# A Mamba block with a mixture of experts: loads, clearing, roots and the place of A rearranged

## What was changed

- The loads are issued in the order: x of the first batch, `win`, the parameters, x of the second batch, the other small weights, the other 14 batches; the shared expert's weights (`wsu`, `wsd`) behind the clearing.
- `x_rows` is cleared in two passes: rows 0 to 511 of each expert, and then rows 512 to 767. The first scatter waits for the first pass, the scatters of batch 2 for the second.
- The waits for constants and small weights stand ahead of round 1 instead of round 0.
- `dt` itself, and not `dt * A`, is summed by TensorE; A is multiplied in where the sum is read.
- The roots of two norms are `exp(-0.5 * ln(v))` on ScalarE instead of a power on GpSimd.
- `LATE` 7 to 6, `PACE` 10 to 11, `EARLY` 13 to 11. Six semaphores `a_dec0` to `a_dec5` become one.

```diff
-LATE = 7
-PACE = 10
+LATE = 6
+PACE = 11
-EARLY = 13
+EARLY = 11
...
# sync
             sp.dma_start(x_all[:, 0:TPB * DM]...).then_inc(ld_x0, 16)
+            sp.dma_start(win[:], T["win"]).then_inc(ld_w, 16)
+            sp.dma_start(hpar[:], ...).then_inc(ld_par, 16)
+            sp.dma_start(alogT[:], T["alogT"]).then_inc(ld_par, 16)
+            sp.dma_start(convp[:], T["convp"]).then_inc(ld_par, 16)
+            sp.dma_start(x_all[:, TPB * DM:2 * TPB * DM]...).then_inc(ld_x1, 16)
...
+            sp.dma_start(x_all[:, 2 * TPB * DM:]...).then_inc(ld_x2, 16)
+            sp.wait_ge(const_pool, 3)
+            for at, j0, j1, done in ((0, 0, WIDE, st_x), (WR, WIDE, CAPT, st_far)):
+                for e in range(NE):
+                    first = 1 + e * CAP + at
+                    sp.dma_start(x_rows[first:first + (j1 - j0) * P].rearrange("(p j) c -> p j c", p=P),
+                                 blank[:, j0:j1]).then_inc(done, 16)
...
# gpsimd
+            def first_factors(b):
+                need(pool, "a_nr", b)
+                pool.tensor_tensor(a_nb[:], a_nm[:], a_rs[:], ALU.mult).then_inc(S["a_nb"], 1)
...
                 scatter_slots(n, 0)
                 b = batch(n, 0)
-                if b is not None:
-                    need(pool, "a_nm", b)
-                    pool.tensor_tensor(a_rs[:], a_ve[:], neghalf[:], ALU.pow).then_inc(S["a_nr"], 1)
-                    need(pool, "a_nr", b, 1)
-                    pool.tensor_tensor(a_nb[:], a_nm[:], a_rs[:], ALU.mult).then_inc(S["a_nr"], 1)
+                if b:
+                    first_factors(b)
...
-                    need(pool, "a_hm", b)
-                    pool.tensor_tensor(h_rst[:], h_ve[:], neghalf[:], ALU.pow).then_inc(S["a_hr"], 1)
-                    need(pool, "a_hr", b, 1)
-                    pool.tensor_tensor(h_nb[:], h_nm[:], h_rst[:], ALU.mult).then_inc(S["a_hr"], 1)
...
                 scatter_slots(n, 3)
+                b = batch(n, 3)
+                if b is not None:
+                    need(pool, "a_hr", b)
+                    pool.tensor_tensor(h_nb[:], h_nm[:], h_rst[:], ALU.mult).then_inc(S["a_hb"], 1)
...
# tensor
-            pe.wait_ge(const_pool, 7)
+            pe.wait_ge(const_pool, 4)
             pe.wait_ge(ld_w, 16)
-            pe.wait_ge(ld_small, 96)
-            pe.wait_ge(const_dve, 1 + XT)
...
             for n in range(21):
+                if n == 1:
+                    pe.wait_ge(const_pool, 9)
+                    pe.wait_ge(ld_small, 64)
+                    pe.wait_ge(const_dve, 2 + XT)
                 mamba(n)
...
# scalar, after the last tap of the convolution
+                b = batch(n, 0)
+                if b is not None:
+                    need(act, "a_nm", b)
+                    f(a_ln[:], a_ve[:], ACT.Ln).then_inc(S["a_nr"], 1)
+                    need(act, "a_nr", b, 1)
+                    f(a_rs[:], a_ln[:], ACT.Exp, scale=-0.5).then_inc(S["a_nr"], 1)
...
# vector
-                    v.tensor_tensor(bias[:]..., ldt[b % 2][:]..., bank[3][:, 0:TPB * NH], ALU.subtract)
+                    v.tensor_tensor(scaled, sums, negA..., ALU.mult).then_inc(S["a_bias"], 1)
+                    need(dve, "a_bias", b, 1)
+                    v.tensor_tensor(bias[:], ldt[b % 2][:], scaled, ALU.subtract).then_inc(S["a_bias"], 1)
...
-                    v.scalar_tensor_tensor(out=dt[:], in0=dtx[:], scalar=0.0, in1=dtl[:], op0=ALU.max, op1=ALU.add)
-                    v.tensor_tensor(dA3[b % 2][:, :, :, 0:NH], dt..., negA..., ALU.mult)
+                    for t in range(TPB):
+                        v.scalar_tensor_tensor(out=dt3[b % 2][:, t, :, 0:NH], in0=dtx..., scalar=0.0, in1=dtl...,
+                                               op0=ALU.max, op1=ALU.add).then_inc(S["a_dt3"], 1)
```

More of the change, by code:

```diff
@@ L111, in build @@
         S = {name: sem(name) for name in ROUND}
-        ld_x0, ld_x1, ld_w, ld_small, ld_c = (sem("ld_" + n) for n in "x0 x1 w small c".split())
+        st_far = sem("st_far")
+        ld_x0, ld_x1, ld_x2, ld_w, ld_par, ld_small, ld_c = (sem("ld_" + n) for n in "x0 x1 x2 w par small c".split())
         st_x, st_y = sem("st_x"), pair("st_y")
@@ L171, in build @@
         a_st, a_mv, a_ve, a_rs = sa("a_st", [P, TPB, 6]), sa("a_mv", [P, TPB, 2]), sa("a_ve", [P, TPB]), sa("a_rs", [P, TPB])
-        a_nm, a_nb, h_nm, h_nb = (sa(n, [P, TPB]) for n in "a_nm a_nb h_nm h_nb".split())
+        a_nm, a_nb, h_nm, h_nb, a_ln, h_ln = (sa(n, [P, TPB]) for n in "a_nm a_nb h_nm h_nb a_ln h_ln".split())
         xn = sa("xn", [P, TPB, DM])
@@ L175, in build @@
         zs = [sa(f"zs{i}", [P, XT, SEQ]) for i in range(2)]
-        dtx, dta, dte, dtl, dt = (sa(n, [P, TPB, NH]) for n in "dtx dta dte dtl dt".split())
+        dtx, dta, dte, dtl = (sa(n, [P, TPB, NH]) for n in "dtx dta dte dtl".split())
         ldt = [sa(f"ldt{i}", [P, TPB, NH]) for i in range(2)]
-        dA3 = [sa(f"dA3{i}", [P, TPB, 3, LANE]) for i in range(2)]
+        dt3 = [sa(f"dt3{i}", [P, TPB, 3, LANE]) for i in range(2)]
         pick = sa("pick", [3 * LANE, NH, P], BF16)
         parts = sa("parts", [3 * LANE, SEQ], BF16)
-        parts_r = sa("parts_r", [3 * LANE, SEQ])
+        alogT, expT, negT = (sa(n, [3 * LANE, 1]) for n in ("alogT", "expT", "negT"))
         Gm = sa("Gm", [P, SEQ + P])
@@ L372, in _ @@
             sp.dma_start(wg[:], T["wg"]).then_inc(ld_small, 16)
[L373 to L381, removed]
+            sp.dma_start(x_all[:, 2 * TPB * DM:].rearrange("p (t d) -> p t d", d=DM),
+                         T["x"][2 * SEQ:].rearrange("(t p) d -> p t d", p=P)).then_inc(ld_x2, 16)
+            sp.wait_ge(const_pool, 3)
[4 more added lines that the diff above has]
+                                 blank[:, j0:j1]).then_inc(done, 16)
             for q in range(2):
@@ L417, in load_tail @@
                 sp.sem_inc(tick_sp, 1)
+            sp.dma_start(wsu[:], T["wsu"]).then_inc(ld_c, 16)
+            sp.dma_start(wsd[:], T["wsd"]).then_inc(ld_c, 16)
             sp.wait_ge(st_x, NE * 16)
+            sp.wait_ge(st_far, NE * 16)
             for q in range(2):
@@ L484, in _ @@
             start(pool, "gpsimd")
+            def first_factors(b):
+                need(pool, "a_nr", b)
+                pool.tensor_tensor(a_nb[:], a_nm[:], a_rs[:], ALU.mult).then_inc(S["a_nb"], 1)
+            pool.memset(ident[:], 0.0)
+            pool.memset(neghalf[:], -0.5).then_inc(const_pool, 1)
             pool.memset(blank[:, :, 0:TOK], 0.0)
@@ L489, in _ @@
             pool.memset(we1[1][:], 0.0).then_inc(const_pool, 1)
-            pool.memset(ident[:], 0.0)
+            pool.wait_ge(const_pool, 3)
+            pool.affine_select(out=ident[:], in_=ident[:], compare_op=ALU.not_equal, fill=1.0, base=0,
+                               pattern=[[-1, P]], channel_multiplier=1).then_inc(const_pool, 1)
             pool.memset(cnt_i[:, NE:], 0)
             pool.memset(ones[:], 1.0)
-            pool.memset(neghalf[:], -0.5)
             pool.memset(base16[:], 0.0)
@@ L496, in _ @@
             pool.memset(lg[:, :, NE:], NONE)
+            for i in range(2):
+                pool.memset(dt3[i][:], 0.0)
+            first_factors(0)
             pool.memset(mask4[:], 0.0)
             pool.memset(pick[:], 0.0)
-            for i in range(2):
-                pool.memset(dA3[i][:], 0.0)
             pool.memset(ones16[:], 1.0).then_inc(const_pool, 1)
-            pool.wait_ge(const_pool, 3)
-            pool.affine_select(out=ident[:], in_=ident[:], compare_op=ALU.not_equal, fill=1.0, base=0,
-                               pattern=[[-1, P]], channel_multiplier=1)
+            pool.wait_ge(const_pool, 5)
             pool.affine_select(out=tri[:], in_=ones[:], compare_op=ALU.is_ge, fill=0.0, base=0,
@@ L514, in _ @@
             for i in range(3):
-                pool.wait_ge(const_pool, 3 + i)
+                pool.wait_ge(const_pool, 5 + i)
                 pool.affine_select(out=pick[:], in_=pick[:], compare_op=ALU.not_equal, fill=1.0, base=-i * LANE,
@@ L535, in scatter @@
                     pool.wait_ge(st_x, NE * 16)
+                if q == WR // SEQ * 12:
+                    pool.wait_ge(st_far, NE * 16)
                 if k == 0:
@@ L793, in mamba @@
                     need(pe, "a_conv0", b + 1)
-                    cum_to_first(1, bank[7]).then_inc(S["a_dec1_ps"], 1)
+                    cum_to_first(1, bank[7]).then_inc(S["a_dec_ps"], 1)
                 b = batch(n, 3)
@@ L822, in mamba @@
                     need(pe, "a_top", b)
+                    need(pe, "a_plA", b - 1)
                     need(pe, "a_exp5", b + 3)
@@ L863, in mamba @@
                     need(pe, "a_yd1", b - 1)
-                    need(pe, "a_dA", b)
-                    sums = [dA3[b % 2][:, t].rearrange("p r l -> p (r l)")[:, 0:PR] for t in range(TPB)]
+                    need(pe, "a_dt3", b)
+                    sums = [dt3[b % 2][:, t].rearrange("p r l -> p (r l)")[:, 0:PR] for t in range(TPB)]
```

(79 more changed lines are left out.)

36 lines of the change are left out of this document (12 added, 24 removed).

## What the kernel has to compute

```python
x = x + layernorm(mamba(layernorm(x)))       # state space layer: 8 heads, 512 inner, state 128
x = x + layernorm(moe(layernorm(x)))         # 64 experts, top 6 of 64, and one shared expert

# in mamba, per batch
dt  = softplus(proj_dt + dt_bias)            # 256 tokens x 8 heads
A   = -exp(A_log)                            # 8 numbers
dA  = dt * A                                 # its running sum gives the decays exp(cum_l - cum_s)

# in moe: the rows of every expert are gathered in a buffer of CAP = 768 rows, the unused ones zero
buf = zeros((64, CAP, 256)).at[expert, place].add(x[token])
y   = (silu(buf @ wg) * (buf @ wu)) @ wd     # weighted, added to the tokens; the shared expert is added too
```

## Baseline

| what | value |
|---|---|
| median of 3 runs (lowest to highest) | 1186.1 us (1185.93 to 1192.44) |
| profiled execution, its own time | 1180.47 us |
| its span | 1178.8 us |
| TensorE matmul busy in the span | 1047.4 us (89%) |
| GpSimd busy in the span | 771.5 us (65%) |
| busy in 260 to 280 us: TensorE, VectorE, ScalarE, GpSimd | 18.95, 18.29, 16.21, 16.93 us of 20 |
| waits for GpSimd's `a_nb` on ScalarE, 234 to 380 us | 14.4 us in 6 waits |
| first shared unit after the experts | 1102.68 us |

### Profiler output for the unedited kernel

The page is one execution under the profiler, slowest core; times in us unless marked ns, Lnnn a source line. Parts: engine busy times, 40 slices in busy tenths (PEclk is TensorE's granted clock), DMA queues, the critical chain, the costliest instruction groups (busy, mean ns, idle before and its releaser), DMA issues.

```text
span 1178.8 us, 22321 instructions
## 1 busy us (share of the span) xinstructions
PE 1047.4 (89%) x5681; PEld 798.5 (68%) x5698; DVE 642.7 (55%) x1829; ACT 552.7 (47%) x1196; POOL 771.5 (65%) x698
## 2 busy tenths in 40 slices
PE   4899999999999789994999999999998999999820
PEld 3788888887878677784667666667575667666620
DVE  2789999999999843211333344333333343343287
ACT  2888888878878634321232333233232233333132
POOL 4244446888888787775263877665565685776576
PEclk9999999999999898997999999999999999999875
DMA  9999999411112123333586999898797999997555
GB/s 330 414 414 414 415 412 326 163 68 68 69 62 74 68 90 118 129 129 136 148 178 167 204 217 228 186 218 192 163 207 159 203 215 211 196 213 151 98 185 195
DMA packets 136419, 230.86 MB, mean 196 GB/s; under 512 B 14880, under 2 KB 113312, under 8 KB 136224
## 3 DMA queue, kind: packets, MB, share of 16 engines
q1 hardware_dynamic: 94528, 168.88, 42.7%
q0 software_dynamic: 41824, 61.21, 26.3%
HBM read 91.58 MB, written 138.44 MB: 195 GB/s over the span
## 4 chain that ended last, share of the span: by engine, by line
PE 46%; issue 2%; DVE 2%; POOL 2%; ACT 1%; DMA 1%; DVEq 0%; ACTq 0%; POOLq 0%; SPq 0%
PE bank L680 28%; PE bank L972 8%; PE bank L977 6%; PE bank L683 5%; POOL x_rows L539 1%; POOL c_rs L666 1%; ACT cn L1281 0%; DVE c_st L1313 0%; DVE cacc L1594 0%; DVE fin L1603 0%; DMA xg<-x_rows 0%; DMA x_rows<-hx,slot_i 0%; DVE c_nm L1321 0%; DMA out<-fin 0%; DVE xgT L1536 0%
## 5 line engine op out<-in xcount | busy, mean ns | idle before, releaser
L623 POOL DMA_INDIRECT y_rows<-eo,rowid x220 | 341.0, 1550 | 205.2 <-issue 98.1
L680 PE MATMUL bank<-xgT,we_all 128*128 128x384 f32 (+1 forms) x1104 | 300.1, 427 | 4.0 <-DVE xgT L1536 2.6
L680 PEld LDWEIGHTS bank<-xgT,we_all 128*128 128x128 f32 x1104 | 177.6, 189 | 94.1 <-issue 8.1
L539 POOL DMA_INDIRECT x_rows<-hx,slot_i x192 | 199.9, 1041 | 58.6 <-issue 53.9
L680 PE MATMUL bank<-xT,win 128*128 128x256 f32 x640 | 151.4, 384 | 0.0
L1545 DVE TENSOR_TENSOR hid<-sg,bank 128x512 f32<-128x512 f32 x64 | 44.0, 688 | 176.1 <-PE bank L680 176.1
L680 PEld LDWEIGHTS bank<-xT,win 128*128 128x128 f32 x640 | 118.3, 193 | 14.3
L1337 DVE SCALAR_TENSOR_TENSOR acc<-bank,convp,acc 128x253 f32<-128x253 f32 (+2 forms) x288 | 116.1, 472 | 5.7 <-ACT acc L1108 5.6
L1256 ACT ACTIVATE eo<-bank,wrow 128x256 f32<-128x256 f32 x128 | 53.6, 470 | 135.8 <-PE bank L977 121.4
L972 PE MATMUL bank<-we_all,hid 128*128 128x256 f32 x440 | 106.7, 382 | 2.1 <-DVE eo L1566 2.1
L972 PEld LDWEIGHTS bank<-we_all,hid 128*128 128x128 f32 x440 | 84.1, 191 | 28.4 <-issue 2.5
(11 more groups left out here) (199 smaller groups left out, 1812.9 us busy)
## 6 DMA issues: line engine op xcount, KB each, us to landing
x_rows<-we_all SPq DMA_DIRECT2D x64, 963.0 KB, 24.7
xg<-x_rows SPq DMA_DIRECT2D x64, 481.5 KB, 3.9
we_all<-in_we SPq DMA_DIRECT2D x64, 368.0 KB, 4.3
y_rows<-we_all SPq DMA_DIRECT2D x2, 4864.0 KB, 46.2
we_all<-in_we SPq DMA_DIRECT2D x64, 128.0 KB
yb<-y_rows SPq DMA_DIRECT2D x32, 256.0 KB, 3.1
we<-in_we SPq DMA_DIRECT2D x128, 48.0 KB
xg<-x_rows SPq DMA_DIRECT2D x28, 160.5 KB, 4.1
```

Of the source, the lines that this page charges most:

```text
L539: pool.indirect_dma_start(x_rows, bass.IndirectOffsetOnAxis(ap=slot_i[f % HRING][:, k:k + 1], axis=0), hx[f % HRING][:, k // TOPK, :], Non ...
L623: pool.indirect_dma_start(y_rows[par], bass.IndirectOffsetOnAxis(ap=idx[:, j:j + 1], axis=0), src[:, j, :], None, bounds_check=YROWS - 1, ...
L680: return nc.tensor.matmul(out, lhsT, rhs, start=first, stop=last)
```

## On the chip

Run time went down by 2.5%.

The changed kernel took 1156.94 us (median of 4 runs, 1154.97 to 1157.56) beside 1186.01 us for the kernel before (4 runs, 1183.11 to 1192.44). The ratio is 0.9745, with a 95% interval of 0.9703 to 0.9786: 29 us faster. The profiled execution has a span of 1155.0 us, after 1178.8 us; that is 23.8 us, as the profiled execution of the kernel before (1180.47 us) was shorter than the four that were timed.

What follows compares the result with a forecast made beforehand. GpSimd has hardly a gap in the rounds, and its scatters set the time at the stage's end. Start -7, handover -22, returned shared units +3 us sum to -26 us: 1159 us, 8 times in 10 between 1146 and 1176.

Steps and rivals of the forecast that it cites:

- The start: At the kernel's start: with waits for constants behind the first round, TensorE begins at about 9 us, second round about 7 us sooner.
- The rounds, taken as unchanged: In the first stage's rounds of 24.4 us: length unchanged within 0.5 us.
- 0.3 us more work in a round: In a round of the first stage: VectorE gets some 0.3 us more work.
- GpSimd was counted as even: In a round: GpSimd loses powers of 0.73 and 0.89 us, gains a scatter of 0.97 us with 0.30 us of issue.
- The end of the scatters: At the first stage's end: nineteen fewer scatters left, 19 x 1.27 = 24 us; handover some 22 us earlier.
- the two shared units: They leave the filling, 2 x 7.8 = 15.5 us, and return after the experts; their products on VectorE cost 2 to 4 us.
- The strongest way to the other side: GpSimd and ScalarE wait on each other, stretching sixteen rounds by 2.5 us each: 1200 us; slower by over 1% had chance 0.06.

## Review

### Why the prediction was right or wrong

The forecast was 1159 us (1146 to 1176), and the kernel took 1156.94 us. The sum was right, but one of its steps was not: it took the rounds of the state space layer (one for each batch) as unchanged within 0.5 us, and the rounds hold two large effects of opposite sign, about -12 us and +19 us, of which 6.95 us were left in this measurement.

Outright, the gain of 29 us has this cause. TensorE starts about 9 us sooner, and the fifteen rounds would be about 12 us shorter, because A is multiplied in behind the sum and the roots left GpSimd. The third gain, 26.32 us for nineteen scatters fewer after the rounds, was paid for in the rounds: a scatter of batch 2 waited 19.04 us for the second clearing pass, and with eleven scatters a round is a little longer than with ten (24.0 after 23.8 us). With the old plan of scatters put back (ten in a round, from one round later on) and all else changed, the kernel took 1156.18 us, the same time; GpSimd's product of M, one in each round, comes 9.72 us sooner in the first round than in the kernel before, and the fifteen rounds behind it are 16.06 us shorter. So in the first measurement the start and the shorter rounds carry the whole gain. The gain at the start is read from the traces, as no run put the old order of loads back. The traces account for 23.8 of the 29 us: the rest lies between the profiled execution of the kernel before (1180.47 us) and its median.

Point by point:

- The start was forecast 7 us shorter for the second round; GpSimd's first product of M came 8.35 us sooner. Right, and by the reason given: the first instructions no longer wait for GpSimd's constants.
- The rounds, taken as unchanged: wrong. VectorE was counted with 0.3 us more work in a round. Ahead of the scatters the rounds became up to 1.0 us shorter instead (23.5 to 23.8 us after 24.5 us), since VectorE was rid of a stretched instruction: the product of dt and A, which takes 0.21 us alone, took 1.29 us when it started 0.04 us behind GpSimd's product `yg`, and VectorE has hardly a gap in these rounds (busy 19.4 of 20 us). In the kernel before that happened in six successive rounds ahead of the scatters and in two of those with scatters; in the others the scatters and the powers made GpSimd late for `yg`, and the product took 0.21 to 0.28 us. Without the powers GpSimd is in time again: with A put back in front of the sum (roots on ScalarE, old plan of scatters) the product took 1.29 us in all fifteen rounds, and the experts began at 548.80 instead of 529.30 us (the kernel took 1196.75 us, 22 us of it from a longer loop over the experts).
- GpSimd was counted as even, two powers of 0.73 and 0.89 us for one scatter of 1.27 us. The sum was right and its use was wrong: GpSimd has hardly a gap in rounds with scatters, so the powers lengthen those rounds, while the eleventh scatter without them cost 0.2 us. With the powers put back, at ten scatters a round, these rounds took 24.7 instead of 23.8 us and the kernel 1165.85 instead of 1156.18 us. A in front of the sum alone lengthened the fifteen rounds by 19.1 us and the powers alone by 7.6 us, which don't add up to the 16 us by which the rounds with the old plan are shorter than before (368.30 - 352.24): the powers keep GpSimd from meeting the product of dt and A. No run put both back together.
- The clearing was left out of the sum. The trace of the kernel before had a sign of it: its first scatter waited 1.81 us for the clearing at 185.75 us, so a plan that begins a round earlier had no slack. In the kernel before, with nothing changed but the plan of scatters, that wait became 25.2 us, and the experts began 4.66 us later (560.72 after 556.06 us). With the clearing in two parts the wait moves to batch 2, and it was 19.04 us in one measurement and 7.19 us in another.
- The end of the scatters, 24 us: right, 26.32 us measured. That the two shared units would cost 2 to 4 us at the very end: a little less, that piece grew by 1.49 us.
- The strongest way to the other side, a ring of waits between ScalarE's roots and GpSimd's products, did not come: the rounds before the scatters were 23.5 to 23.8 us, where the kernel before had 24.5 us.

A time in the forecast range was therefore partly luck: measured once more, with the second pass at 330 to 336 instead of 291 to 297 GB/s and a wait of 7.19 us, the same kernel took 1143.10 us, outside the range.

The Trainium skill, SBUF — State Buffer, section "Who interferes with whom", states that a VectorE instruction with two SBUF inputs contends with a GpSimd instruction that reads SBUF, and that the order of issue decides which of the two blocks. This case's traces agree for the product of dt and A: started 0.04 us behind GpSimd's product of 1.27 us, it took 1.29 us, and two instructions that also have two inputs but start before that product took 0.18 us each.

### What to carry to other kernels

Work that is moved earlier reaches its inputs earlier: before a transfer is brought forward, look in the old trace whether it already waits for its input (here 1.81 us), for then there is no slack at all. In a round that one engine fills without a gap, look for instructions that take several times as long as their size asks, and see which instruction of another engine they start behind and end with; here one small instruction more, in another place, made the rounds shorter. And a total that comes out right is no proof of its terms: cut both traces at the same events and compare the pieces.

### What the runs showed of the hardware

- The same second clearing pass, from the same program, went at 291 to 297 GB/s in one measurement's profile and at 330 to 336 GB/s in another's. The kernel's time was 14 us shorter in the second, 11.6 us of it in the rounds that wait for this pass, while each measurement's own runs agreed within 4 us. A kernel with the same pass and the powers on GpSimd had 334 to 338 GB/s on another chip than the second, and the chip of the first measurement isn't on record.
- In two kernels whose loop over the experts has the same source, that loop took 23 us longer (569.5 and 570.1 us, 546 to 548 us in all others), with VectorE waiting for no other engine. The two were measured on two chips, each beside kernels with the short loop. In the run with A in front of the sum, this is one of the places in VectorE's timeline:

```profile
675.61 0.69 DVE L1571 COPY xgT<-bank 128x512 f32<-128x512 f32 x1 [4.61 <-issue]
676.21 0.16 DVE L1573 COPY rowid<-xg 128x4 int32<-128x4 int32 x1
...
677.82 0.17 DVE L1574 COPY wrow<-xg 128x4 f32 x1 [1.45 <-issue]
```

What these kernels changed lies ahead of the loop in VectorE's program. The stop is shown, the reason is not. The Trainium skill, Runtime: NRT & Kernel Launch, section "Instruction fetch mechanics", states that a taken branch to a target outside the fetched window stalls until it is fetched. The six later places at which TensorE waited for VectorE's `hid` in this run (679.92, 742.52, 806.46, 890.99, 966.72 and 1033.05 us) lie 71 us apart in mean, eight experts, which is one turn of VectorE's loop. The profile has a queue that it calls instruction, and in it a burst of six to eight packets begins 8 to 11 us ahead of each of the six. That fits a fetch at the turn. It doesn't show which engine's fetch it is, and the number of packets alone doesn't tell the slow loop from the fast: the queue `q14 instruction` has 39 in the kernel before, 69 in the changed kernel, whose loop took 547 us, 69 in the kernel before with the new plan alone, and 100 in this run.
